# First-layer weights in two parts summed on VectorE, group 2 copied within SBUF, one weight split on GpSimd

**Profiler page.** One profiled execution on the slowest core, in us unless ns is written; L12 is line 12 of the kernel. 1 busy time (PEld: TensorE's weight loads), 2 busy tenths in 40 slices (PEclk: granted clock), 3 DMA queues, 4 the chain that ended last, 5 costly groups with the idle time before them and its releaser, 6 DMA issues.

```text
span 117.6 us, 1919 instructions; the slowest of 8 cores (113.1 to 117.6 us)
## 1 busy us (share of the span) xinstructions
PE 104.1 (89%) x593; PEld 80.2 (68%) x593; DVE 78.6 (67%) x222; ACT 54.8 (47%) x181; POOL 74.7 (64%) x75
## 2 busy tenths in 40 slices
PE   3982699995999919799999999979999999999992
PEld 2761599442546808578888877758878788787991
DVE  3016350379498869998999969759948897990010
ACT  0060011458444981257971369780366587712111
POOL 1789200188988899979999954994845969740000
PEclk9999655699999999999999999999999999999999
DMA  0682798000043831650000204999980000000000
GB/s 7 89 257 42 217 385 261 4 6 5 6 25 71 226 82 29 189 132 1 3 6 3 25 14 127 302 345 265 345 264 21 0 0 3 0 6 0 0 6 0
DMA packets 10068, 11.07 MB, mean 94 GB/s; under 512 B 4754, under 2 KB 8655, under 8 KB 9930
## 3 DMA queue, kind: packets, MB, share of 16 engines
q1 hardware_dynamic: 8982, 9.76, 28.5%
q10 hardware_dynamic: 404, 1.02, 3.0%
q0 software_dynamic: 672, 0.17, 2.6%
HBM read 10.75 MB, written 0.19 MB: 93 GB/s over the span
## 4 chain that ended last, share of the span: by engine, by line
PE 46%; DMA 18%; issue 11%; DVE 8%; SPq 7%; POOL 6%; ACT 2%; DVEq 0%; ACTq 0%; POOLq 0%
PE strip L918 8%; PE strip L922 7%; PE strip L919 7%; DMA shifted<-x_fields 7%; PE acc L878 6%; DMA found<-in_tables,rows 4%; PE acc L951 4%; POOL found L471 4%; SPq L431 3%; DMA select_raw<-in_select 3%; DVE spread L549 3%; DVE z L576 2%; PE strip L935 2%; DMA x_fields<-found 2%; SPq L404 2%
## 5 line engine op out<-in xcount | busy, mean ns | idle before, releaser
L609 DVE SCALAR_TENSOR_TENSOR scaled<-strip,x_t,scaled 128x128 f32<-128x128 f32 x140 | 38.0, 341 | 2.1 <-PE strip L904 1.7
L471 POOL DMA_INDIRECT found<-in_tables,rows x21 | 22.0, 1049 | 15.4 <-PE strip L904 10.7
L918 PE MATMUL strip<-w_hi,x_hi 128*128 128x512 f32 x70 | 30.6, 437 | 0.7 <-DVE w_lo L538 0.7
L487 POOL TENSOR_TENSOR added<-added,product 128x512 f32<-128x512 f32 x19 | 25.9, 1361 | 6.2 <-ACT product L727 5.1
L727 ACT ACTIVATE product<-strip,x_t 128x128 f32<-128x128 f32 x76 | 21.7, 377 | 16.7 <-PE strip L922 13.7
L922 PE MATMUL strip<-w_hi,x_lo 128*128 128x512 f32 x70 | 27.3, 390 | 0.0
L919 PE MATMUL strip<-w_lo,x_hi 128*128 128x512 f32 x70 | 27.2, 388 | 0.0
L878 PE MATMUL acc<-z,w 117*128 117x256 f32 (+1 forms) x70 | 15.8, 373 | 3.1 <-DVE z L576 3.0
L878 PEld LDWEIGHTS acc<-z,w 117*128 117x128 f32 x70 | 12.4, 218 | 6.2 <-DVE z L576 4.2
L918 PEld LDWEIGHTS strip<-w_hi,x_hi 128*128 128x128 f32 x70 | 13.2, 188 | 4.3 <-issue 1.3
L922 PEld LDWEIGHTS strip<-w_hi,x_lo 128*128 128x128 f32 x70 | 13.1, 188 | 3.0 <-DVE x_lo L583 0.2
(11 more groups left out here) (80 smaller groups left out, 98.3 us busy)
## 6 DMA issues: line engine op xcount, KB each, us to landing
w<-in_L_rec_f SPq DMA_DIRECT2D x1, 2496.0 KB, 13.5
shifted<-x_fields SPq DMA_DIRECT2D x9, 273.0 KB
w_raw<-in_L_rec_f SPq DMA_DIRECT2D x4, 512.0 KB, 4.5
wt<-in_W_top SPq DMA_DIRECT2D x1, 768.0 KB, 15.0
wt<-in_W_top SPq DMA_DIRECT2D x1, 512.0 KB, 15.9
w_raw<-in_L_rec_f SPq DMA_DIRECT2D x1, 448.0 KB, 7.1
w<-in_w_upper ACTq DMA_DIRECT2D x1, 409.5 KB
w_mirror<-in_w_lower ACTq DMA_DIRECT2D x1, 409.5 KB
```

The lines of the kernel that those rows point to most:

```text
L471: pool.indirect_dma_start(out=found[:, n, :], out_offset=None, in_=a["tables"][:, :], in_offset=bass.IndirectOffsetOnAxis(ap=rows[:, n:n + ...
L487: pool.tensor_tensor(added[:, u % 2, :, :], added[:, u % 2, :, :], product[:, product_number(u, k) % PRODUCTS, :, :], ALU.add).then_inc(ad ...
L609: dve.scalar_tensor_tensor(into, strip[:, slot_of_strip(q) % Y_BANKS, j, :], x0_t[:, u, f:f + 1], onto, ALU.mult, ALU.add).then_inc(scale_ ...
L918: pe.matmul(into, x1_hi[:, columns], hi, start=True, stop=False)
```

**Timings so far.**

| | before |
|---|---|
| time, median of 3 runs | 121.48 us (120.25 to 121.7) |
| the profiled execution's own time | 119.41 us |
| its span, slowest core (core 3) | 117.6 us |
| spans of the eight cores | 113.1 to 117.6 us |
| TensorE matmul busy | 104.1 us, 89% |
| VectorE busy | 78.6 us, 67% |
| GpSimd busy | 74.7 us, 64% |
| ScalarE busy | 54.8 us, 47% |
| TensorE busy between 50 and 60 us, 60 and 72 us, 80 and 103 us | 10.00, 12.00 and 23.00 us |

**Computes.**

```python
e = jnp.stack([tbl_0[ids[:, 0]], ..., tbl_38[ids[:, 38]]], axis=1)    # (512, 39, 16)
x0 = xk = e
outs = []
for W in (f0, f1, f2):                    # (39*39, 128), (128*39, 128), (128*39, 128)
    z = jnp.einsum('bfd,bgd->bfgd', x0, xk).reshape(b, f * g, d)
    xk = jnp.einsum('bpd,pm->bmd', z, W)
    outs.append(xk)
z = jnp.sum(jnp.concatenate(outs, axis=1), axis=-1)                   # (512, 384)
h = jnp.concatenate([z, dense_ctx], axis=1)
h = jnp.maximum(h @ W_top1 + b_top1, 0.0)
h = jnp.maximum(h @ W_top2 + b_top2, 0.0)
y = h @ W_top3
```

**Change tried.** The first-layer weights are loaded in two parts (tiles 0 to 3, then 4 to 6), the second part issued by SyncE once the first gather of group 0 has landed, and VectorE adds the halves of each part between its products. Group 2 goes the way of groups 0 and 1 (`SELECTED = 3`): its gathered rows are copied within SBUF by five transfers (`move`), and TensorE selects `thrice` and the seven `shifted` tiles. The low part of the last piece of the layer-1 weights is computed by GpSimd. The places of the steps among the strips, the split of strips between ScalarE and VectorE and the numbers of warming matmuls are set anew. The loads of the layer-1 weights no longer wait for the gathers of group 1.

```diff
--- before.py
+++ after.py
@@ -51,7 +51,7 @@
 GATHERED_IN = [[1] * GATHERS[0], [GATHERS[1]], [1] * GATHERS[2]] + [[count - 1, 1] for count in GATHERS[3:]]
 PICKED = 2
 
-SELECTED = 2
+SELECTED = 3
 FIRST_GATHER = [sum(GATHERS[:g]) for g in range(GROUPS + 1)]
 
 
@@ -90,16 +90,16 @@
 PER_STRIP = 4
 STRIPS = -(-FIELDS // PER_STRIP)
 ALL_STRIPS = SUBS * STRIPS
-BY_ACT = ((0, 2, 4, 7), (0, 2, 3, 5, 7), (0, 2, 4, 6, 7), (0, 1, 4, 7), (0, 2, 4, 6, 8), (0, 3, 5, 8), (1, 3, 6, 8), (0, 2, 5, 7))
+BY_ACT = ((0, 2, 3, 5, 7), (0, 2, 4, 6, 7), (0, 2, 5, 7), (0, 2, 4, 6, 7), (0, 2, 3, 5, 7), (0, 1, 3, 6), (0, 2, 5, 7), (0, 1, 4, 7))
 BY_DVE = tuple(tuple(k for k in range(STRIPS) if k not in of_sub) for of_sub in BY_ACT)
 PRODUCTS = 6
 W1_PIECE = 8
 W1_PIECES = -(-FIELDS // W1_PIECE)
 
 
-W1_BY_POOL = tuple(range(W1_PIECES - 0, W1_PIECES))
-HIGH_W1_AT = {0: 0, 3: 1, 5: 2, 11: 3, 14: 4}
-LOW_W1_AT = {3: 0, 4: 1, 8: 2, 12: 3, 16: 4}
+W1_BY_POOL = tuple(range(W1_PIECES - 1, W1_PIECES))
+HIGH_W1_AT = {0: 0, 1: 1, 4: 2, 6: 3, 15: 4}
+LOW_W1_AT = {1: 0, 4: 1, 8: 2, 11: 3}
 
 
 HALF_B = OWN // 2
@@ -110,10 +110,11 @@
 
 Y_BANKS = 7
 
-WARM_UP = 20
+WARM_UP = 18
 WARM_PARTS = 1
-WARM_PRODUCTS = 0
-WARM_X1 = 3
+WARM_PRODUCTS = 1
+WARM_X1 = 2
+WARM_SUM = 0
 TOP1 = H1 // P
 TOP2 = H2 // P
 
@@ -122,8 +123,8 @@
 W0_FIRST = 4
 GATHERS_AHEAD = FIRST_GATHER[2]
 GATHERS_BEHIND = FIRST_GATHER[3] + 0
-GATHERS_IN = {(0, 0): 3, (0, 1): 3, (1, 1): 1, (1, 2): 1, (2, -1): 1, (2, 2): 1}
-W1_BY_POOL_IN = {}
+GATHERS_IN = {(0, 0): 2, (0, 1): 3, (1, 0): 1, (1, 2): 2, (2, 0): 1, (2, 1): 1}
+W1_BY_POOL_IN = {(1, -1): 0}
 
 
 class Plan(NamedTuple):
@@ -143,10 +144,10 @@
 SPREAD_AT = 1
 
 PLANS = {
-    1: Plan(split=2, thrice=4, tiles=(4, 5), products=(4, 6), x0_t=8, kept=8, layer0=(9, 9), x1=9),
-    2: Plan(split=10, thrice=None, tiles=(), products=(13, 14, 15, 16), x0_t=12, kept=13, layer0=(16, 18, 18, 19), x1=19),
-    3: Plan(split=20, thrice=None, tiles=(), products=(28, 30, 31, 34), x0_t=24, kept=26, layer0=(34, 34, 34, 37), x1=38),
-    4: Plan(split=42, thrice=None, tiles=(), products=(47, 49, 51, 52), x0_t=46, kept=48, layer0=(51, 53, 55, 55), x1=56),
+    1: Plan(split=2, thrice=3, tiles=(3, 5), products=(4, 6), x0_t=7, kept=7, layer0=(8, 8), x1=8),
+    2: Plan(split=8, thrice=10, tiles=(13, 15, 16, 18), products=(13, 15, 17, 18), x0_t=10, kept=10, layer0=(18, 18, 19, 19), x1=19),
+    3: Plan(split=18, thrice=None, tiles=(), products=(21, 26, 29, 34), x0_t=22, kept=23, layer0=(27, 35, 35, 37), x1=38),
+    4: Plan(split=43, thrice=None, tiles=(), products=(47, 49, 51, 54), x0_t=48, kept=48, layer0=(53, 54, 56, 56), x1=58),
 }
 
 
@@ -316,6 +317,7 @@
         pick_in = sem("pick_in")
         pick_thrice_ready = sem("pick_thrice_ready")
         w0_in = sem("w0_in")
+        w0_rest_in = sem("w0_rest_in")
         w0_ready = sem("w0_ready")
         w1_in = [sem(f"w1_in_{i}") for i in range(W1_PIECES)]
         w1_hi_ready = sem("w1_hi_ready")
@@ -440,11 +442,11 @@
             sp.wait_ge(ids_in, 16)
             sp.dma_start(mask[:], a["mask"]).then_inc(mask_in, 16)
             sp.dma_start(pick[:], a["pick"]).then_inc(pick_in, 16)
-
+            sp.wait_ge(gathered[0][0], 16)
+            for into, of in ((w0, "w0_upper"), (w0_mirror, "w0_lower")):
+                sp.dma_start(into[:, W0_FIRST:T0, :], a[of][:, W0_FIRST:T0, :]).then_inc(w0_rest_in, 16)
             wait_gathered(sp, 0)
-            load_w1(0)
-            wait_gathered(sp, 1)
-            for i in range(1, W1_PIECES):
+            for i in range(W1_PIECES):
                 load_w1(i)
             for g in range(PICKED, SELECTED):
                 move(g)
@@ -505,9 +507,6 @@
             pool.wait_ge(rows_ready, 1)
             for n in range(GATHERS_AHEAD):
                 gather(n)
-            pool.wait_ge(w0_in, 32)
-            for tiles in (slice(0, W0_FIRST), slice(W0_FIRST, T0)):
-                pool.tensor_tensor(w0[:, tiles, :], w0[:, tiles, :], w0_mirror[:, tiles, :], ALU.add).then_inc(w0_ready, 1)
             pool.wait_ge(strip_ready, 1)
             for n in range(GATHERS_AHEAD, GATHERS_BEHIND):
                 gather(n)
@@ -552,6 +551,9 @@
                                   mask[:].rearrange("p (k b d) -> p k b d", k=1, d=1).to_broadcast(shape),
                                   ALU.mult).then_inc(spread_ready, 1)
 
+            def sum_w0(tiles):
+                dve.tensor_tensor(w0[:, tiles, :], w0[:, tiles, :], w0_mirror[:, tiles, :], ALU.add).then_inc(w0_ready, 1)
+
             def low_x0(g):
                 dve.wait_ge(x0_hi_ready, g + 1)
                 dve.tensor_tensor(x0_parts[LOW_ROW:PART_ROWS, columns_of(g)],
@@ -631,8 +633,14 @@
             for part in range(GATHERS[0]):
                 spread_found(0, part)
             low_x0(0)
-            for i in range(TURNS[0]):
-                products0(0, i)
+            dve.wait_ge(w0_in, 32)
+            sum_w0(slice(0, W0_FIRST))
+            products0(0, 0)
+            products0(0, 1)
+            dve.wait_ge(w0_rest_in, 32)
+            sum_w0(slice(W0_FIRST, T0))
+            products0(0, 2)
+            products0(0, 3)
             sum_x1(0)
 
             dve.wait_ge(x0_t_ready, 1)
@@ -744,9 +752,8 @@
 
             act.wait_ge(ids_in, 16)
             act.dma_start(select_raw[:], a["select"]).then_inc(select_in, 16)
-            act.dma_start(w0[:], a["w0_upper"]).then_inc(w0_in, 16)
-            act.wait_ge(select_in, 16)
-            act.dma_start(w0_mirror[:], a["w0_lower"]).then_inc(w0_in, 16)
+            for into, of in ((w0, "w0_upper"), (w0_mirror, "w0_lower")):
+                act.dma_start(into[:, 0:W0_FIRST, :], a[of][:, 0:W0_FIRST, :]).then_inc(w0_in, 16)
 
             act.wait_ge(parts_set, 1)
             act.copy(y[:], x0_parts[0:1, N - OWN:N].bitcast(F32))
@@ -988,6 +995,8 @@
             for i in range(TURNS[0]):
                 pe.wait_ge(w0_ready, 1 if tiles_of(0, i)[-1] < W0_FIRST else 2)
                 layer0(0, i)
+                if i == TURNS[0] // 2 - 1:
+                    keep_warm(WARM_SUM)
             keep_warm(WARM_X1)
 
             pe.wait_ge(x0_t_ready, 1)
```

**Estimate beforehand.** The prediction took the slowest core to set the time, its TensorE never idle from 50 to 103 us. Terms at the start and group 2 summed to minus 4.6 us; taking a little less gave 117.3 us, range 114.3 to 120.6.

**Outcome.** Run time went down by 5.7%.

| | before | after |
|---|---|---|
| time, median of 4 runs | 120.87 us (120.02 to 121.7) | 113.88 us (113.51 to 114.45) |
| the profiled execution's own time | 119.41 us | 113.51 us |
| its span, slowest core | 117.6 us (core 3) | 111.7 us (core 5) |
| spans of the eight cores | 113.1 to 117.6 us | 109.8 to 111.7 us |
| lowest granted clock of a core in that execution | 0.956 | 0.985 |

The ratio is 0.943, with a 95% interval of 0.932 to 0.954: 7.0 us less by the medians.

A forecast was written before the change was run, and what follows sets the result against it.

The forecast's parts named there:

- the middle: The group 2 part of the forecast: operands copied within SBUF, eight added selections, split moved to GpSimd; minus 1.4 us.
- the discount for PSUM banks: Taking a little less than the summed minus 4.6 us, as some would turn into waits for PSUM banks.
- The clock, minus 1.5 us: TensorE's idle gap at the start: a shorter gap spares some cores the fall to a lower clock, minus 1.5 us.
- The spread, minus 2.3 us: At the start, VectorE's last group 0 spread falls from 2.62 to about 0.3 us without GpSimd's add beside it.
- The add on VectorE, plus 0.6 us: At the start, VectorE adds the weight halves in about 1.1 us, half hidden under TensorE's selections: plus 0.6 us.
- Group 2, minus 2.4 plus 1.3 minus 0.3 us: TensorE's DRAM wait removed, minus 2.4; eight added selections, likelier 1.3; split moved off VectorE, minus 0.3 us.
- The other side: Strongest counter-case: five group 2 PSUM-bank turns wait 0.6 us each, start gains 1 us, clock still falls: 122.5 us.
- The path: Slowest core's TensorE never idles from 50 to 103 us, so time saved ahead of that should reach the end.

**Why the prediction was wrong.**

It forecast 117.3 us, range 114.3 to 120.6, from a sum of minus 4.6 us of which it took 4.2. Measured were 113.88 us, minus 7.0 us. The direction and both places were right. The step that failed is the size of one term, what a wait of TensorE costs through its clock: it was put at minus 1.5 us and measured minus 2.6. That is 1.1 of the 2.6 us by which the measured gain (6.8 us, from the 120.66 us of the kernel before beside the experiments) exceeds the 4.2. Another 1.6 lie in the middle of the kernel and 0.4 in the discount for PSUM banks; spread and add gave 0.5 less than forecast. The cause of the 1.6 is open.

**The main cause.** The long wait at the start let TensorE's granted clock fall from 2.4 towards 1.2 GHz on most cores, and the change keeps it up. Two numbers show it. With the old start put back into the changed kernel the time was 117.7 us; with nine useless matmuls in the wait, and the long spread left as it was, it was 115.07 us, 2.6 us less (2.3 if the 0.3 us between the two sessions are taken off). And over all 21 executions of the kernel before with clocks on record, 104 of the 168 core spans had a mean clock below 0.978, against 1 of 32 after. Those at 0.994 or more took 111.7 us in the mean before and 110.55 after, only 1.2 us apart; the kernel's time is that of the slowest core, and in all 21 executions before it was one of the fallen.

**The clock, minus 1.5 us.** The prediction saw it (0.52 on core 3 against 1.00 on core 2, spans of 117.6 and 113.1 us) but took a third of the difference of 4.5 us, "an estimate below the difference of the spans". On core 3 before the stretch from x_parts of group 0 to the copy of the layer-0 output took 6.4 us at the low clock; on core 5 after it took 3.7 us, with VectorE's adds of the weights in it, and 3.4 us on a core at full clock with the old start. One stretch alone costs a fallen core 3.0 us. The measured term is minus 2.6 us. With eight cores and the slowest as the time, the bad case is the usual one, so the term should have been taken near these 3.0 us.

**The spread, minus 2.3 us.** The reading was right (VectorE's spread runs beside GpSimd's add), the cause of its end only half: the prediction took the last gather as landing at 10.03 us as before. With the weights loaded in two parts its spread begins about a microsecond earlier or more (at 9.1 us at the latest, against 9.98 to 10.86 before), and the loads alone, with the add left on GpSimd, already removed the collision and brought 4.1 us. Of the 3.8 us that the start brings in the changed kernel, 1.2 us are left when 2.6 are put down to the clock, against a forecast of 1.7 for spread and add. Where did the rest of the 2.3 go? On the slowest core of the changed kernel TensorE stands 2.9 us for the layer-1 weights at the first strip: the lead of 6.2 us over core 3 shrinks to 3.9. This new wait was not foreseen; on core 4 after, 2.3 us of it were followed by a fall of the clock (0.83 from 13 to 23 us).

**The add on VectorE, plus 0.6 us.** It takes 0.69 and 0.55 us, together near the forecast 1.1. The stretch that holds it is 3.7 us long against 3.4 without it, so about 0.2 us show.

**Group 2, minus 2.4 plus 1.3 minus 0.3 us.** Minus 1.4 us were forecast for the middle. With the start changed first, the step to the whole change is minus 1.4 (115.3 to 113.88 us); on the old start the same step is minus 3.0 (120.66 to 117.7). The gains of the parts, 5.4 and 3.0 us, come to 8.4 and together measure 6.8 to 7.0, so they overlap; in either order the start gave more than the 3.2 us forecast for it. Where the overlap lies is shown in part. In the profiled executions the stretch from the first strip with split weights to the end took, in the mean of the eight cores, 81.05 us before and 79.25 with only the middle changed, 80.19 with only the start changed and 79.35 after: minus 1.8 and minus 0.8. The prediction had no term for falls of the clock later than the start. With only the start changed six cores fell after 23 us, four of them at group 1 (0.55 to 0.75 from 23 to 26 us) and two in the wait for group 2 (0.76 from 36 to 43 us); with the whole change none did. What these falls cost is not shown: in the profiled execution of the kernel before, the three slowest cores stood at 1.00 from 23 to 50 us. Within the middle, the path through SBUF was not separated from the split on GpSimd and the new places among the strips.

**The other side** was to come from five turns at a PSUM bank with 0.6 us of waiting each. The turns wait 1.4 us in all, on TensorE of core 5. (Its terms, 1 us less from the start, 1.4 less from the middle and 3 us of waiting on top of 121.48 us, add up to 122.1 us and not to the 122.5 that it named.)

**The path.** The prediction read TensorE as never idle from 50 to 103 us. It left out 72 to 80 us, where core 3 before waited 0.66 us for a product of the last group. That changes little: the slowest core after was 3.9 us ahead at the first strip with split weights and 5.9 us ahead at the end.

The Trainium skill bears on two of these steps. The Trainium skill, "TensorE: Matmul & The Clock Gate", Part 1, says that how long the same kernel runs cold varies from run to run with the phase of the gate's free-running window. The trace agrees in kind: core 2 of the kernel before stood idle for 2.61 us at the start and kept 1.00, core 5 for 2.72 us and went to 0.83. That the phase made this difference is not shown by any trace here. The Trainium skill, "SBUF — State Buffer", section "SBUF: two separate sides", says that GpSimd and a VectorE operation with two SBUF inputs lock a shared port pair, and that whichever starts first gets it while the other blocks. The lock agrees with the rows, the order does not: on core 3 the spread started at 10.03 us, 0.24 us ahead of the first of the two adds, and ended at 12.65, after both (12.49). On core 0 it started 0.14 us behind the first add and took 1.29 us. By the recorded starts, the one that came first waited longest.

**What to carry to other kernels.**

A wait of TensorE costs its length and then, on some cores, a stretch at half clock; in a program on eight cores whose time is the slowest core's, as soon as several cores show the fall, price it by the stretch that it lengthens on a fallen core (3.0 us here) and not by a share of that. Test it cheaply: fill the wait with matmuls that nobody reads, ahead of the wait and not behind it. When two engines collide, ask what sets the moment of the collision as well: smaller loads ahead of a gather removed it here without moving any work.

**What the runs showed of the hardware.**

- A VectorE multiplication of 128 columns that takes 0.29 us took 1.2 to 1.3 us when it began just behind a GpSimd add and 2.3 to 3.0 us when it began ahead of or with it: it then ended after the second add too, although VectorE was recorded first.
- Waits of 2.6 to 2.7 us on TensorE let the clock of one core fall and not that of another in the same execution. Over the kernel before and the one with the old start put back, none of the six cores that waited 0.5 to 1.7 us for the last spread of group 0 fell, and eight of the ten that waited 2.35 to 3.66 us did. Shorter waits can be followed by a fall elsewhere: with only the start changed, a core that waited 1.12 us for group 1 stood at 0.55 from 23 to 26 us.
- Nine 512-column matmuls took 2.34 us at full clock and 4.21 us begun after a wait of 2.74 us.
- Loads ahead of them delay small gathers: with two loads of 409.5 KB the third spread of the kernel before started at 9.98 to 10.86 us on its eight cores, with two of 234 KB and the rest later it started at 9.1 us at the latest in the kernel after. With the whole loads and the add moved to VectorE it began between 9.0 and 11.2 us, so the delay varies much from core to core.
